# Layers as a pipeline over batches: a batch's attention blocks in 64 slots, with the preceding batch's feed-forward and adapter among them, and the gate by Tanh

## The chip, the cores and the metric

One core of a Trainium2 chip runs the whole program in one launch. The metric is the device time of that launch in microseconds. Engines work from queues of their own, in order, and wait for each other by semaphores: TensorE (PE), VectorE (DVE), ScalarE (ACT), GpSimd (POOL) and SyncE (SP), which here only issues DMAs.

## The reference

Four layers run on x of 16 batches x 512 rows x 512 columns (fp32):

```python
x = L0(x)                      # finite differences of A*f and B*f, f + dt*df, max with 0
# L1: transformer block, D 512, 16 heads of 32, feed-forward 2048
x = ln(x) * (1 + scale[b]) + shift[b]            # adaptive norm, scale and shift from the time step
q, k, v = x @ Wq + bq, x @ Wk + bk, x @ Wv + bv
s = q_h @ k_h.T / sqrt(32) + attention_bias[b, h] ; s = where(mask[b], -inf, s)   # 16 x 512 x 512 each batch
x = x + softmax(s) @ v @ Wo + bo
h = ln(x) * g2 + beta2
a = h @ W1 + b1
x = x + (a * sigmoid(1.702 * a)) @ W2 + b2
# L2: adapter: 512 -> 128, exact gelu, the batch's expert 128 x 128, 128 -> 512, residual, norm, gamma, beta
# L3: rotation of neighbouring columns by theta[b] and phi[b]
```

The attention bias alone is 268 MB that has to be read.

## The kernel before, in words

`field_step` computes L0 for all batches and writes x1 to HBM. `prepare` computes the scale and shift rows, the angles and the expert's row numbers. Neither is changed in its work. `layers` then runs L1 to L3, batch after batch; it is where the change lies.

A product in `layers` is split in three: both factors are held as a high part (rounded to fp32r) and a low part (what is left), and three fp32r matmuls of 512 columns add high x high, high x low and low x high (`split_product`, L840). So a product of a 128 x 512 factor with a 512 x 512 one is 12 matmuls, called a group here. A high part is made by ScalarE (a copy), a low part by VectorE (a subtraction). Weights are loaded in each batch anew, by SyncE, 256 KB at a time, and split too: `split_hi` on ScalarE (L683), `split_lo` on GpSimd (L619), here in chunks of 128 x 1024, with four raw buffers and four split ones, two of which lie in V and a stack.

A batch has these stages, one after the other:
- Input: adaptive norm on VectorE (`adapt`), turn into xT by TensorE (`turn`, L849: 16 transposes of 128 x 128), Q and K of the first head group, V.
- Attention: 4 head groups of 16 blocks; a block is one head and 128 queries. `score_block` (L909, L910) is a matmul with the stacked parts of Q and K and one that adds the mask; `score_step` on VectorE (L1098, L1099) adds the bias, which a DMA has put into `prob`, and takes the row's extreme; `exp` on ScalarE (L692) writes back with the sum; `turn_block` (L921) turns the block in 4 transposes; ScalarE copies it out of PSUM (L713); `pv` (L944) multiplies four blocks with V. At the end of a group the inverse sums are turned (`turn_scales`) and multiplied in. Q and K of the later groups are made in pieces of 2 matmuls between blocks (`qk_piece`, L885). Scores run 7 blocks ahead of turns (S_LEAD), exps 6. Scores, turned blocks, projections and contexts have two PSUM banks each; the four banks of the feed-forward sum are the same as those of scores and turned blocks, so attention and feed-forward can't be in flight together.
- Output product O with residual and norm (L1161, L490 to L494; the root is GpSimd's, L624), turn, high and low parts (L794, L686, L1070).
- Feed-forward: 16 chunks of 128 columns; `ff1` and `ff2` are a group each, the gate is one ScalarE operation (L804, Gelu_apprx_sigmoid with the bias from PSUM), then high part (L808) and low part (L1174). Meanwhile VectorE adapts the next batch's input.
- Tail: y (L1194), turn, down, gelu (L826), expert (L1037), up (L1043), the next batch's turns, Q, K and V among them; norm, gamma, beta (L1224, L1225) and rotation (L1230, L1235) on VectorE, store.

ScalarE changes its function tables three times a batch (L760, L782, L826). GpSimd adds the row biases bo, b2 and up_b to 128 x 2048 tiles (L644, L658, L670).

The orders are written out by hand in each engine's program. The lead of the loads is set by semaphore counts: a bias load of the next group follows the turn that frees its buffer, 16 blocks before it is used.

## Time and profile before

| | |
|---|---|
| three runs | 4783.8, 4788.75, 4789.75 us, median 4788.75 |
| profiled execution | span 4771.2 us from the first to the last instruction; the page gives no other time of it |
| TensorE busy | 4186.0 us (88%), 25480 matmuls |
| VectorE, ScalarE, GpSimd busy | 2611.2 (55%), 2466.4 (52%), 1289.7 (27%) |
| mean granted TensorE clock | 0.955 |
| read from HBM, written | 527.20 MB, 33.62 MB |
| chain that ended last | PE 56%, DVE 11%, SPq 7%, ACT 6%, issue 5% |

Busy is the time in which an engine has at least one instruction under way; matmul ends are modelled, so the time from one start to the next tells more of TensorE than its busy time. The chain goes back from the last instruction to what released each step. [...]

### The profile page before, as it was taken

Reading aid. Unit: us, or ns where it says so; the run is one execution under the profiler, and the core shown is the slowest. Engines: PE = TensorE matmul, PEld = TensorE weight load, DVE = VectorE, ACT = ScalarE, POOL = GpSimd, SP = SyncE. Lnnn points to the kernel's source line nnn. Section 1 sums busy time; section 2 is a strip of 40 time slices with the busy share of each in tenths; the row PEclk is TensorE's granted clock in tenths of the full one; section 3 lists DMA queues with packets and bytes.
Section 4 is the critical chain, followed back from the end, with each engine's and each line's share of the span. In section 5 each row is a group of like instructions: output and inputs, shape, how many; then the busy total and the mean of one; then the engine's idle time right before and its main releaser. Section 6 shows DMA issues by size and latency. Waiting matters only on the chain.

```text
span 4771.2 us, 70346 instructions
## 1 busy us (share of the span) xinstructions
PE 4186.0 (88%) x25480; PEld 3020.1 (63%) x25720; DVE 2611.2 (55%) x5784; ACT 2466.4 (52%) x4664; POOL 1289.7 (27%) x653
## 2 busy tenths in 40 slices
PE   6994898989889888988889898988889898988887
PEld 3442676766667676766667676766667676766665
DVE  8993546364554546364554546364555536464553
ACT  0001746456473746456473746456473746556472
POOL 0001141423223141423323141423324141423313
PEclk9996999999999999999999999999999999999998
DMA  3224636455363636445363636455363636445361
GB/s 123 107 98 139 186 126 200 135 151 166 110 194 107 186 126 199 135 144 173 110 189 111 186 126 200 135 147 165 106 195 113 182 130 183 145 129 183 98 185 45
DMA packets 530310, 700.10 MB, mean 147 GB/s; under 512 B 45216, under 2 KB 250832, under 8 KB 529968
## 3 DMA queue, kind: packets, MB, share of 16 engines
q1 hardware_dynamic: 512560, 660.98, 45.4%
q10 hardware_dynamic: 16896, 33.56, 1.8%
q8 instruction: 209, 3.42, 0.3%
q14 instruction: 133, 1.09, 0.1%
q0 software_dynamic: 512, 1.05, 0.1%
HBM read 527.20 MB, written 33.62 MB: 118 GB/s over the span
## 4 chain that ended last, share of the span: by engine, by line
PE 56%; DVE 11%; SPq 7%; ACT 6%; issue 5%; DMA 3%; POOL 3%; another core or an unknown queue 0%; POOLq 0%; DVEq 0%; ACTq 0%
PE bank L840 34%; SPq L535 6%; PE bank L921 5%; PE bank L885 5%; PE bank L909 4%; PE bank L944 4%; PE bank L910 2%; DVE prob L1099 2%; DMA stack<-parts 2%; DVE parts L1174 2%; DMA V<-in_L_cond_W 1%; ACT probT L713 1%; ACT prob L692 1%; DVE parts L1084 1%; PE bank L849 1%
## 5 line engine op out<-in xcount | busy, mean ns | idle before, releaser
L619 POOL TENSOR_TENSOR w<-w_raw,w 128x1024 fp32r<-128x1024 f32 x240 | 580.6, 2419 | 2033.8 <-ACT w L683 1902.3
L692 ACT ACTIVATE prob<-prob,low 128x512 f32<-128x512 f32 x1024 | 736.7, 719 | 166.0 <-DVE low L1099 166.0
L1174 DVE TENSOR_TENSOR parts<-gel,parts 128x512 fp32r<-128x512 f32 x256 | 261.5, 1021 | 893.6 <-ACT parts L808 893.6
L713 ACT ACTIVATE probT<-bank 128x512 f32<-128x512 f32 x1024 | 608.3, 594 | 244.3 <-PE bank L921 229.5
L921 PE MATMUL bank<-ident,prob 128*128 128x128 f32 x4096 | 638.7, 280 | 96.4 <-ACT probT L713 67.9
L1099 DVE CUSTOM_DVE_ANT_0 prob<-bank,prob 128x512 f32<-128x512 f32 x1024 | 696.8, 681 | 0.0
L921 PEld LDWEIGHTS bank<-ident,prob 128*128 128x128 f32 x4096 | 500.9, 144 | 204.3 <-issue 77.2
L909 PE MATMUL bank<-stack 128*128 128x512 f32 x1024 | 485.2, 476 | 101.1 <-DMA stack<-parts 54.5
L1098 DVE COPY fence<-cur 128x1 f32<-128x1 f32 x1024 | 155.7, 152 | 664.4 <-PE bank L910 325.7
L619 POOL TENSOR_TENSOR stack<-V,stack 128x1024 fp32r<-128x1024 f32 x144 | 352.0, 2446 | 597.3 <-ACT stack L683 593.4
L840 PE MATMUL bank<-xT,stack 128*128 128x512 f32 x1920 | 490.1, 404 | 24.9 <-DVE xT L1070 13.9
L885 PE MATMUL bank<-xT,w 128*128 128x512 f32 x1152 | 419.5, 466 | 59.0 <-POOL w L619 59.0
L840 PEld LDWEIGHTS bank<-xT,stack 128*128 128x128 f32 x1920 | 360.0, 191 | 140.2 <-DVE xT L1070 34.1
L804 ACT ACTIVATE gel<-bank,b_col 128x512 f32<-128x512 f32 x256 | 176.1, 688 | 505.7 <-PE bank L840 505.7
L840 PE MATMUL bank<-xT,w 128*128 128x512 f32 x1536 | 379.7, 396 | 0.0
L683 ACT ACTIVATE w<-w_raw 128x1024 fp32r<-128x1024 f32 x240 | 253.9, 1058 | 242.3 <-PE bank L840 219.7
L840 PE MATMUL bank<-w,parts 128*128 128x512 f32 x1536 | 372.2, 393 | 6.3 <-DVE parts L1174 6.3
L840 PE MATMUL bank<-stack,parts 128*128 128x512 f32 x1536 | 373.6, 392 | 0.0
L840 PE MATMUL bank<-w,xT 128*128 128x512 f32 x1536 | 369.5, 398 | 1.8
L840 PEld LDWEIGHTS bank<-w,parts 128*128 128x128 f32 x1536 | 287.2, 188 | 77.4 <-DVE parts L1174 13.3
L840 PEld LDWEIGHTS bank<-w,xT 128*128 128x128 f32 x1536 | 286.2, 188 | 78.6 <-DVE xT L1110 8.8
L840 PEld LDWEIGHTS bank<-xT,w 128*128 128x128 f32 x1536 | 288.3, 188 | 68.5
(174 smaller groups left out, 5809.9 us busy)
## 6 DMA issues: line engine op xcount, KB each, us to landing
prob<-in_fside_Bx16xSxS SPq DMA_DIRECT2D x512, 512.0 KB, 4.9
stack<-parts SPq DMA_DIRECT2D x1024, 128.0 KB, 2.4
V<-in_L_cond_W SPq DMA_DIRECT2D x256, 256.0 KB, 3.6
w_raw<-in_L_cond_W SPq DMA_DIRECT2D x256, 256.0 KB, 2.9
field<-in_x SPq DMA_DIRECT2D x16, 1024.0 KB, 5.4
x<-total ACTq DMA_DIRECT2D x16, 1024.0 KB, 5.9
xin<-x SPq DMA_DIRECT2D x16, 1024.0 KB, 5.6
w_raw<-in_L_cond_Wv SPq DMA_DIRECT2D x64, 256.0 KB, 2.8
```

Source lines behind the costliest of these rows:

```text
L535: sp.dma_start(stack[g % 2][DH * quad:DH * (quad + 1), j, :, :].bitcast(F32), parts[DH * j:DH * (j + 1), q:q + step + 1:step, :].bitcast(F ...
L619: pool.tensor_tensor(w[s][:, 1, :], w_raw[s], w[s][:, 0, :].bitcast(F32), ALU.subtract).then_inc(w_lo[s], 1)
L683: act.activation(w[s][:, 0, :], w_raw[s], ACT.Copy).then_inc(w_hi[s], 1)
L692: act.activation(prob[:, i, :], prob[:, i, :], ACT.Exp, bias=low[:, i:i + 1], scale=-1.0, accum_out=total[:, g % 2, i:i + 1]).then_inc(exp ...
L713: act.activation(probT[:, i % 8, :], turned[e % 2][:], ACT.Copy).then_inc(turned_copied[e % 2], 1)
L840: mm = t.matmul(dst, stat(hs, k), mov(hm, k), start=start and n == 0, stop=stop and n == count - 1)
L885: mm = t.matmul(proj[c][:], weight(0, hs)[:, KB * c + k, :], xT[hm][:, k, :], start=n == 0, stop=n == len(QK_TERMS) - 1)
L909: t.matmul(score[i % 2][:], stack[g % 2][:, j, 0, q * P:(q + 1) * P], stack[g % 2][:, j, 1, :], start=True, stop=False)
L921: mm = t.transpose(turned[e % 2][:, k * P:(k + 1) * P], prob[:, i, k * P:(k + 1) * P], ident[:])
L944: mm = t.matmul(context[g % 2][DH * j:DH * (j + 1), q * P:(q + 1) * P], V[:, k, P * g + DH * j:P * g + DH * (j + 1)], probT[:, HG * (q % 2 ...
L1099: v.tensor_tensor_reduce(prob[:, i, :], score[i % 2][:], prob[:, i, :], -1.0, MIN_START, ALU.add, ALU.min, low[:, i:i + 1]).then_inc(score ...
L1174: v.tensor_tensor(parts[:, 2 * (f % 2) + 1, :], gel[:, f % 2, :], parts[:, 2 * (f % 2), :].bitcast(F32), ALU.subtract).then_inc(g_lo, 1)
```

## The change

`layers` is written anew; the arithmetic stays but for the gate.

- **Slots.** An engine's program is a loop over n = 0 to 16 and slots s = 0 to 63. Slot t = 64 n + s turns attention block t (one of batch n); the score of block t + 3 (LEAD) is made at its start and the exp of block t + 2 (EXP_LEAD). At fixed slots of pass n the groups of batch n - 1 (O, turn, feed-forward, tail) and of batch n + 1 (norm, turn, first Q and K, V) are put between score and turn. Pass 0 has no n - 1, pass 16 no attention.
- **PSUM.** Four banks `sums` serve O, x, z and y turns, feed-forward sum, V, down, expert and up; one bank each is left for projections, scores, turned blocks and context.
- **Weights** in units of 128 x 512 (two raw buffers, a ring of six split ones). The split of unit m stands one slot after the release of unit m - 6, its load follows the low part of unit m - 2.
- **Bias** loads for two blocks, issued at odd slots, 7 blocks ahead; `prob` holds 8 blocks, `stack` is single.
- **Gate.** VectorE takes (a + b1) / 2 from PSUM, ScalarE Tanh(1.702 of it), VectorE (tanh + 1) x half; high and low parts as before, into `gparts` of their own.
- **Tail.** gamma and beta go from VectorE to GpSimd; the store from ScalarE's queue to SyncE's. The mask is made in four parts. The high parts of O's and the feed-forward's factor have tiles of their own (`zT`); xin is double.

The blocks below are, in order, constants, banks, SyncE's loads, ScalarE's splits, TensorE's slot, gate, gamma and beta.

```diff
+SLOTS = 64
+LEAD, EXP_LEAD = 3, 2
+PROBS, TURNED = 8, 6
+RING, RAWS = 6, 2
+QK_AT = ((51, 52), (0, 1), (14, 15), (31, 33))
+CTX_SCALE_AT, CTX_LAST_AT, O_AT = 2, 3, 5
+Z_TURN_AT = 10
+FF_AT = 13
+STATS_AT, ADAPT_AT, LOAD_X_AT, EXPERT_AT = 18, 26, 11, 20
+Y_AT, X_TURN_AT, Y_TURN_AT = 47, 49, 51
+DOWN_AT, EXPERT_MM_AT, UP_AT = 53, 54, 55
+V_AT = (53, 54, 57, 58)
+NORM_AT, ROTATE_AT = 57, 63
+CTX_AT = 60
+def ff1_slot(f):
+    return FF_AT if f == 0 else FF_AT + 2 + 2 * f - 1
+def ff2_slot(f):
+    return FF_AT + 2 + 2 * f + 2 if f < NF - 1 else Y_AT
+def split_slot(m):
+    return UNITS[m - RING][1] + 1 if m >= RING else -3
...
-        proj, score, turned, context = bank[0:2], bank[2:4], bank[4:6], bank[6:8]
-        turns = bank[6:8] + bank[2:4]
-        ff_sum = bank[2:6]
+        sums, proj, score, turned, context = bank[0:4], bank[4], bank[5], bank[6], bank[7]
...
+                def next_units(slot):
+                    for m in range(RAWS, len(UNITS)):
+                        if split_slot(m - RAWS) == slot:
+                            sp.wait_ge(w_lo, m - RAWS + 1)
+                            load_unit(sp, m)
...
+                def split_hi(slot):
+                    for m in range(len(UNITS)):
+                        if split_slot(m) == slot:
+                            act.wait_ge(raw_in[m % RAWS], 16 * (m // RAWS + 1))
+                            if m >= RING:
+                                await_release(m - RING)
+                            act.activation(w[m % RING][:, 0, :], raw[m % RAWS][:], ACT.Copy).then_inc(w_hi, 1)
...
+                        if t + LEAD < BLOCKS:
+                            score_block(t + LEAD)
+                        if s % 16 == 0 and 0 < t <= BLOCKS:
+                            turn_scales(t // 16 - 1)
...
+                        if t < BLOCKS:
+                            turn_block(t)
+                        if s % 4 == 1 and 5 <= t <= BLOCKS + 1:
+                            pv(t // 4 - 1)
...
-                        act.activation(gel[:, s, :], proj[s][:], ACT.Gelu_apprx_sigmoid, bias=col["b1"][:, f:f + 1]).then_inc(proj_read[s], 1)
+                                    act.activation(gel[:, 0, :], gel[:, 1, :], ACT.Tanh, scale=1.702).then_inc(f_tanh, 1)
+                            v.tensor_scalar(gel[:, 1, :], proj[:], col["b1"][:, f:f + 1], 0.5, ALU.add, ALU.mult).then_inc(f_wide, 1)
+                            v.scalar_tensor_tensor(gel[:, 1, :], gel[:, 0, :], 1.0, gel[:, 1, :], ALU.add, ALU.mult).then_inc(f_gel, 1)
...
-                    link(v.tensor_tensor(res[:], res[:], bcast(row["gamma"]), ALU.mult))
-                    link(v.tensor_tensor(res[:], res[:], bcast(row["beta"]), ALU.add))
+                                pool.wait_ge(normed, 2 * a + 1)
+                                pool.tensor_tensor(tok[:], tok[:], bcast(row["gamma"]), ALU.mult).then_inc(normed, 1)
+                                pool.wait_ge(normed, 2 * a + 2)
+                                pool.tensor_tensor(tok[:], tok[:], bcast(row["beta"]), ALU.add).then_inc(affine, 1)
```

Weight units are released in this order, with the slot: O's four at 8; W1's at 13, 16, 18, ... 44; W2's at 17, 19, ... 45 and 47; Q and K at 0 and 1, 14 and 15, 31 and 33, 51 and 52; V's four at 58. In ScalarE's slot the order is: copy of scales, exp, copy of the turned block, Q's or K's high part, context, z, gate, y, gelu, x, V, split. In VectorE's: score step, context scaling, inverse, Q or K, O and norm, low part, bias and half, gate, input statistics and norm, tail (y, y's low parts, down, expert, up, norm, rotation), mask, context's low part.

## Rows read from the trace of the kernel before

**Rows 1.** Page, part 1: busy us (share) xinstructions.

```profile
PE 4186.0 (88%) x25480; PEld 3020.1 (63%) x25720; DVE 2611.2 (55%) x5784; ACT 2466.4 (52%) x4664; POOL 1289.7 (27%) x653
```

**Rows 2.** The chain that ended last: start us, us, what.

```profile
877.19 9.35 PE bank L840 x39
...
4614.20 1.01 PE bank L944 x32
...
4642.55 9.33 PE bank L840 x39
...
4730.32 2.50 DVE tok L1194 x4
...
4758.45 2.30 DVE res L1225
...
4762.23 4.22 DVE res L1235 x4
```

**Rows 3.** Windows: stretch, length, busy (count) PE PEld DVE ACT POOL, clock, DMA, GB/s.

```profile
560.00:600.00 40.00, 32.29 (x308) 23.99 (x309) 20.34 (x62) 25.25 (x50) 9.88 (x7) 1.00 0.24 80
...
856.00:882.00 26.00, 19.98 (x84) 15.37 (x84) 12.41 (x29) 11.88 (x17) 11.32 (x8) 0.93 0.61 191
882.00:964.00 82.00, 81.61 (x353) 65.91 (x352) 28.14 (x44) 33.59 (x43) 39.01 (x19) 1.00 0.40 131
964.00:1005.00 41.00, 32.36 (x134) 23.09 (x133) 31.92 (x51) 13.22 (x20) 13.62 (x9) 0.96 0.31 77
1005.00:1122.00 117.00, 103.77 (x974) 73.62 (x989) 67.91 (x222) 92.02 (x211) 16.49 (x7) 0.96 0.61 187
```

**Rows 4.** Timeline, TensorE and VectorE in attention: start us, us, engine, line, operation.

```profile
4602.18 0.48 PE L909 MATMUL bank<-stack 128*128 128x512 f32 x1
...
4602.93 0.15 DVE L1098 COPY fence<-cur 128x1 f32<-128x1 f32 x1
...
4603.08 0.48 PE L909 MATMUL bank<-stack 128*128 128x512 f32 x1
...
4603.61 0.08 DVE L1099 DVE_READ_ACCUMULATOR2_ANT low<- 128x1 f32 x1
```

**Rows 5.** Timeline, TensorE: feed-forward groups, then a turn and up.

```profile
883.56 2.97 PE L840 MATMUL bank<-xT,w 128*128 128x512 f32 x12
...
889.12 2.97 PE L840 MATMUL bank<-xT,w 128*128 128x512 f32 x12
...
967.51 2.72 PE L849 MATMUL bank<-ident,tok 128*128 128x128 f32 x16 [2.58 <-DVE tok L1194]
...
978.75 3.10 PE L1043 MATMUL bank<-up_T,wide 128*128 128x512 f32 x6 [1.31 <-DVE wide L1209]
```

**Rows 6.** Timeline, ScalarE in attention.

```profile
1032.33 0.71 ACT L692 ACTIVATE prob<-prob,low 128x512 f32<-128x512 f32 x1
...
1033.70 0.71 ACT L692 ACTIVATE prob<-prob,low 128x512 f32<-128x512 f32 x1
```

**Rows 7.** Groups by line: xcount | busy us, mean ns of one | idle before.

```profile
L804 ACT ACTIVATE gel<-bank,b_col 128x512 f32<-128x512 f32 x256 | 176.1, 688 | 505.7 <-PE bank L840 505.7
...
L1079 DVE TENSOR_SCALAR wide<-bank,bq_col 128x512 f32<-128x512 f32 x64 | 47.9, 748 | 7.7 <-PE bank L840 7.7
```

**Rows 8.** Timeline, GpSimd and VectorE around 1020 us.

```profile
1017.01 2.37 POOL L619 TENSOR_TENSOR w<-w_raw,w 128x1024 fp32r<-128x1024 f32 x1 [9.37 <-ACT w L683]
1019.34 4.51 POOL L644 TENSOR_TENSOR xin<-xin,bo_row 128x2048 f32<-128x2048 f32 x1
...
1019.65 4.76 DVE L1084 TENSOR_TENSOR parts<-wide,parts 128x512 fp32r<-128x512 f32 x1
```

**Rows 9.** Page, part 6: DMA issues, KB each, median us to landing.

```profile
w_raw<-in_L_cond_W SPq DMA_DIRECT2D x256, 256.0 KB, 2.9
```

**Rows 10.** Groups by line, ScalarE: a table load.

```profile
L760 ACT ACT_TABLE_LOAD x15 | 19.2, 1283 | 0.3
```

**Rows 11.** Timeline, TensorE: the first scores.

```profile
461.12 0.85 PE L909 MATMUL bank<-stack 128*128 128x512 f32 x2
```

More of the change, by code:

```diff
@@ L833, in _, with products @@
             @block.tensor
[L834 to L835 removed]
+            def _(te):
+                filled = {"qk": 0, "ff": 0}
+                def products(dst, stat, mov, ks, start, stop):
                     n, count = 0, 3 * len(ks)
@@ new lines, in o_fill @@
+                def o_fill(a, q):
+                    held = [unit("o", a, k) for k in range(KB)]
+                    if q == 0:
+                        te.wait_ge(ctx_lo, G * a + G)
+                        if a:
+                            te.wait_ge(up_read, TB * a)
+                        te.wait_ge(v_copied, TB * min(a + 2, B))
+                    mm = products(sums[q][:], lambda h, k: zT[h][:, k, q * P:(q + 1) * P], lambda h, k: held[k][:, h, :], range(KB), True, True)
+                    mm.then_inc(o_full, 1)
@@ new lines, in ff1, with ff2 @@
+                def ff1(a, f):
+                    held = unit("w1", a, f)
+                    if f == 0:
+                        te.wait_ge(z_lo, KB * a + KB)
+                    await_proj()
+                    mm = products(proj[:], lambda h, k: blocks(held[:, h, :])[:, k, :], lambda h, k: zT[h][:, k, :], range(KB), True, True)
+                    mm.then_inc(f_full, 1)
+                    filled["ff"] += 1
+                def ff2(a, f):
+                    held = unit("w2", a, f)
+                    te.wait_ge(g_lo, NF * a + f + 1)
+                    for q in range(TB):
+                        mm = products(sums[q][:], lambda h, _: gparts[:, f % 2, h, q * P:(q + 1) * P], lambda h, _: held[:, h, :], range(1),
+                                      f == 0, f == NF - 1)
+                    mm.then_inc(ff2_done, 1)
@@ new lines, in tail @@
+                def tail(a, c, s):
+                    if s == DOWN_AT:
+                        for k in range(KB):
+                            te.wait_ge(y_lo, KB * a + k + 1)
+                            mm = products(sums[0][:], lambda h, k: down[h][:, k, :], lambda h, k: zT[h][:, k, :], (k,), k == 0, k == KB - 1)
+                        mm.then_inc(down_full, 1)
+                    if s == EXPERT_MM_AT:
+                        te.wait_ge(hid_ready, a + 1)
+                        te.wait_ge(sel_in, 16 * (a + 1))
+                        te.matmul(sums[0][:], sel_T[:], gel[:, 0, :], start=True, stop=True).then_inc(expert_full, 1)
+                    if s in (UP_AT, UP_AT + 1):
+                        if s == UP_AT:
+                            te.wait_ge(mixed, a + 1)
+                        for q in (2 * (s - UP_AT), 2 * (s - UP_AT) + 1):
+                            if c < B and q in (1, 2):
+                                te.wait_ge(v_copied, TB * c + q)
+                            te.matmul(sums[q][:], gel[:, 1, q * P:(q + 1) * P], up_T[:], start=True, stop=True).then_inc(up_full, 1)
```

1234 lines of the change are left out of this document (591 added, 643 removed).

## The prediction

> **What bounds the kernel now.** I read the busy shares first [rows 1]: TensorE is busy 4186.0 of 4771.2 us, no other engine over 55%. The chain that ended last has one piece that returns with every batch, the first long run of feed-forward products: at 877.19 us in batch 1, at 4642.55 in batch 15 [rows 2]. So a batch takes (4642.55 - 877.19) / 14 = 269.0 us, and 16 of them are nine tenths of the span. The windows of one batch [rows 3] show what it consists of: feed-forward, 82 us with TensorE full; attention, 117 us with 103.8 busy; between them two short stages (normalise and turn; tail with adapter, turns, Q, K, V) with 20.0 of 26 and 32.4 of 41 busy.
>
> Busy time counts overlapping ends, so I build TensorE's need from start to start. One attention block is a score, a mask add and a turn: 4602.18 to 4603.08, 0.90 us [rows 4]. The value product of four blocks is 1.01 [rows 2]. A group of 12 products of 512 columns is (889.12 - 883.56) / 2 = 2.78 us; a turn of 16 pieces 2.7; a full-precision product of two instructions 3.10 / 3 = 1.03 [rows 5]. A batch has 64 blocks (57.6), 16 value products (16.2), 4 turns of scales (4 x 0.35 = 1.4), 49 groups (8 Q and K, 4 V, 4 O, 1 down, 32 feed-forward: 136.2), three turns (8.1), expert and up (5 x 1.03 = 5.2): 224.7 us. Of 269.0, 44.3 are waits and cold clock. That is all the change can win: 16 x 44 = 700 us.
>
> **The mixed stretch (slots 13 to 46).** The change lays out 64 slots of one block each and puts the preceding batch's groups into them. In these 34 slots stand 31 feed-forward groups and 4 Q or K groups: 34 x 0.90 + 9 x 1.01 + 2 x 0.35 + 35 x 2.78 = 137.7 us. Does something else bind? A filled slot lasts 0.90 + 2.78 = 3.7 us, a pair 7.4. ScalarE in a pair: two times exp, accumulator read and copy, 1.37 from start to start [rows 6]; Tanh, high part and two weight splits, each at most 0.69 [rows 7]: 5.5 us. VectorE: two score steps (4602.93 to 4603.69, 0.8 with its semaphore [rows 4]), bias and half, gate, low part at 0.75 each [rows 7], at most three operations of an adaptation, 2.2: 6.1. Scores, turned blocks and projections have one bank each now; that costs nothing here, since 2.78 us of products lie between two uses. The low part is finished a slot before its product. I take the stretch as TensorE-bound.
>
> GpSimd can stand in VectorE's way: a low part whose two inputs lie in SBUF took 4.76 us, from just after GpSimd began a bias add of 4.51 until its end [rows 8]. A split of a weight unit is half of the 2.37 in the same rows, so about 1.25, and a low part waits no longer than that, within the slack.
>
> **The other 30 slots (47 to 63, then 0 to 12)** hold 224.7 - 137.7 = 87.0 us of TensorE work and all serial steps. I lay them out one after the other by the same durations. An empty slot can't be shorter than 1.6 us: the next score waits for the step on the last one, 0.75 until that starts (4602.18 to 4602.93 [rows 4]) and 0.8 of its own. TensorE loses:
> - Slots 47 to 51, 5 us. Four adds of y, 2.5 us [rows 2], are queued on VectorE before the next score step: 2.2. The turns of y need the four banks that x's turns hold until copied and subtracted: 2.8.
> - Slots 52 to 54, 4 us. y's low parts are queued behind Q's low part and K's bias; then the expert product waits for Gelu, itself behind the copy of slot 53 and a table load (1.28 [rows 10]).
> - Slots 59 and 60, 11 us. The four O units are all split in slot 59, since the four V units before them are released together in 58, but there are two raw buffers. ScalarE does two and waits for the third, all exps and copies behind it: GpSimd is in gamma and beta (two adds or multiplies of 4.5 us, the size of the one in rows 8), then come its low part (1.25), SyncE's load (2.9 to landing [rows 9]; 3.3 taken, for a busy queue), the high part (0.6), and the last of it once more for the fourth.
> - Slots 61 to 63, 3.5 us. ScalarE catches up at 2.1 us a slot, since the context's high parts stand there too.
> - Slots 63 to 1, 2 us. The rotation is 5.7 us of VectorE (4760.75 to 4766.45 [rows 2]) ahead of the next score step, with Q's bias behind it.
> - Slots 2 to 5, 3 us: empty slots and the last context.
> - Slots 9 to 13, 11 us. Again four units are split in one slot (9): some 5 us of wait on ScalarE with z's high parts behind it; then GpSimd's 4.5 us add of b2 blocks z's low parts, as in rows 8.
>
> Together 39.5: 137.7 + 87.0 + 39.5 = 264.2. The clock: in 856:882 it is 0.93 on average [rows 3], so 3.6 us at half rate, 1.8 lost. The gap at 59 and z's turn again stand before dense work: +2. Waits that I did not list, 0 to 6: +2. So 268 us a batch against 269.0: what the overlap wins in attention is lost where the work is sparse.
>
> **The ends.** The first score stands at 461 us [rows 11]; six weight units through two buffers add some 4. The first pass has attention alone: 16 times 6.75 (three slots of 1.6, one of 1.95) = 108, Q and K of later groups 12, x's turns, Q, K and V of the next batch 17, buffer waits 10, and 8 for bias loads that are issued only 7 blocks ahead (estimate: twice the size of a weight load, so 5 us to landing): 155. The last pass has feed-forward alone: 5 up to slot 5, O 11, z 16, feed-forward 91.5, tail 41 as now (4730.3 to 4771.2) and 4.4 more, as gamma and beta cost 2 x 4.5 on GpSimd against 2 x 2.3 on VectorE [rows 2, 8]: 169. Sum: 465 + 155 + 15 x 268 + 169 = 4809 us of span. The span before is 4771.2, the median of its runs 4788.75, 17.5 more; I add that: 4826, so **4825 us**. With P for the period the time is 806.5 + 15 P; it equals today's at P = 265.5. Fill and drain together cost 324 where a period costs 269.
>
> **The gate by Tanh** gives VectorE 256 x 2 operations of 0.75 (24 us a batch, hidden in the slack above) and takes nothing from TensorE. Bounds: 0 to 1 us for each of a batch's 16 chunks. The exponential has 15 table loads at L760 in 16 batches [rows 10]: the first found its set loaded by the preparation's Tanh. So Tanh between exps should load nothing.
>
> **Rivals.**
> 1. *Faster: the splits hardly stall.* If ScalarE's wait at slots 59 and 9 goes, 11 + 5 us: P = 252, 4587 us. If only the part behind gamma and beta goes, 5 us: P = 263, 4752 us. It decides from P below 265.5, 2.5 us from my value. For it: my losses are many small estimates. Against it: with two buffers the third unit can't be there before a low part and a load, 1.25 + 2.9 us.
> 2. [...]
> 3. *The clock falls in empty slots.* Those 16 would grow by 0.7 us each: P = 279, 4992 us. Against it: in 560:600 TensorE had gaps at nearly every block (busy 32.3 of 40) and the clock stayed 1.00 [rows 3]. [...]
> 4. *Tanh and exp need different table sets*: two loads of 1.28 + 0.3 in a pair of slots make ScalarE 8.7 of 7.4 us, 1.3 x 16: P = 289, 5142 us. The load missing in the first batch speaks against it. [...]
>
> **How the numbers follow.** Forecast (P 265 to 271; 4780 to 4872) 0.50, rival 1 0.30, rival 2 0.14, rivals 3 and 4 0.03 each. A measurement of this kernel tells 0.2% (10 us, 0.6 us of P) from no change. Faster: rival 1 and a tenth of the forecast, 0.35; same 0.08; slower 0.57. The range takes in the near half of rival 1 and the near part of rival 2: 4660 to 4990.
>
> **What would show it.** TensorE's period between the first feed-forward groups of two batches; no idle over 0.3 us in slots 13 to 46; ScalarE waiting 8 to 10 us for a weight load once a batch, behind two GpSimd operations of 4.5 us; a two-input VectorE operation of over 3 us beside the add of b2. I am wrong if the waits at the splits are missing, if filled slots last over 4 us, or if table loads number hundreds.

## The result, and the profile after

The change makes the kernel slower: 4940.74 us, median of 4 runs (4936.5 to 4945.6), against 4786.27 before (4 runs), ratio 1.0335, 95% interval 1.0314 to 1.0356. The forecast was 4825. Its direction was right, its range holds the time, its size is a quarter of what came: +39 us over that median where +154 were measured.

The page's first part, of the kernel after, beside [rows 1]:

```profile
span 4943.8 us, 72563 instructions
PE 4197.9 (85%) x25315; PEld 3075.7 (62%) x25720; DVE 2912.8 (59%) x6296; ACT 2416.5 (49%) x5064; POOL 1550.6 (31%) x1069
```

TensorE is busy about as long as before (4186.0 us), while the span has grown by 172.6 us: the time in which it has nothing under way rose from 585 to 746 us, which is 161 of the 173 us. Its busy time holds stretches at half clock in both kernels: in windows of 2 us the granted clock, as a share of the full one, is mostly 1.00, and 0.50 in 870:872 before and in 1738:1750 after (the mean over the span is 0.955 before, 0.935 after). "Half clock" and "full clock" stand for these two values. The profiled execution took 4945.61 us, 1.8 more than its span. TensorE's timeline at the first feed-forward group of batches 0, 14 and 15 (start, duration; the idle time before it in brackets):

```profile
703.02 4.91 PE L824 MATMUL bank<-zT,w 128*128 128x512 f32 x12 [1.12 <-issue]
...
4574.15 4.72 PE L824 MATMUL bank<-zT,w 128*128 128x512 f32 x12 [1.11 <-issue]
...
4806.58 4.57 PE L824 MATMUL bank<-zT,w 128*128 128x512 f32 x12 [11.27 <-issue]
```

So the period is (4574.15 - 703.02) / 14 = 276.5 us, where [rows 2] gave 269.0. And the same twelve products take 4.6 to 4.9 us here, not 2.8, at a granted clock of 0.58, 0.61 and 0.63 (703.0:708.0, 4574.1:4578.9, 4806.5:4811.2). Windows of one pass (slots 0 to 13, 14 to 46, 47 to 60, 61 to 63), columns as in [rows 3]:

```profile
1475.20:1538.15 62.95, 46.95 (x312) 34.63 (x316) 36.17 (x84) 28.83 (x61) 15.32 (x11) 0.84 0.53 159
1538.15:1674.98 136.83, 135.72 (x858) 106.44 (x871) 81.52 (x188) 80.39 (x171) 49.98 (x39) 1.00 0.57 159
1674.98:1735.69 60.71, 51.89 (x318) 38.37 (x322) 34.08 (x91) 30.98 (x68) 22.40 (x13) 0.94 0.35 104
1735.69:1754.04 18.35, 6.83 (x53) 4.29 (x52) 9.15 (x17) 8.39 (x18) 8.97 (x5) 0.63 0.56 157
```

The mixed stretch is full of TensorE at full clock (135.7 of 136.8). The waits stand mainly in the first and the last window, at clocks of 0.84 and 0.63, and what they wait for is to be seen in the timelines. Around slots 59 to 61, ScalarE, GpSimd, SyncE and TensorE:

```profile
1735.03 1.17 ACT L691 ACTIVATE w<-raw 128x512 fp32r<-128x512 f32 x2
1743.30 0.63 ACT L691 ACTIVATE w<-raw 128x512 fp32r<-128x512 f32 x1 [7.09 <-DMA raw<-in_L_cond_Wo]
1744.80 0.63 ACT L691 ACTIVATE w<-raw 128x512 fp32r<-128x512 f32 x1 [0.88 <-DMA raw<-in_L_cond_Wo]
...
1730.08 4.59 POOL L658 TENSOR_TENSOR tok<-tok,gamma_row 128x2048 f32<-128x2048 f32 x1 [1.98 <-DVE tok L1023]
1734.75 4.57 POOL L660 TENSOR_TENSOR tok<-tok,beta_row 128x2048 f32<-128x2048 f32 x1
1739.29 2.84 POOL L616 TENSOR_TENSOR w<-raw,w 128x512 fp32r<-128x512 f32 x2
...
1740.76 1.74 SPq L507 DMA_DIRECT2D raw<-in_L_cond_Wo  x2
...
1746.76 1.08 PE L886 MATMUL bank<-ident,prob 128*128 128x128 f32 x4 [10.34 <-ACT probT L707]
1747.78 1.94 PE L907 MATMUL bank<-probT,V_last 128*32 128x128 f32 x32
```

ScalarE splits two units and stands 7.1 us before the third. The low parts of the first two wait on GpSimd until beta's 4.57 us end at 1739.3; only then is the raw buffer free, the load goes out at 1740.8 and is split at 1743.3. Behind the splits in ScalarE's queue stands the copy of a turned block, and for that TensorE waits 10.34 us. The turn and value product that follow run at half clock: 1.08 and 1.94 us at 0.50 in 1746.70:1749.72, where the same two took 0.60 and 1.08 at 1.00 from 1601.51 on. (Records of matmuls overlap: the turn lasts 1.08 and the product starts 1.02 after it.)

At slots 9 to 12 (ScalarE, GpSimd, VectorE, TensorE):

```profile
1519.44 1.40 ACT L691 ACTIVATE w<-raw 128x512 fp32r<-128x512 f32 x2 [5.99 <-DMA raw<-in_L_cond_W]
...
1522.60 4.52 POOL L644 TENSOR_TENSOR res<-res,b_row 128x2048 f32<-128x2048 f32 x1
...
1523.39 4.87 DVE L1114 TENSOR_TENSOR zT<-gel,zT 128x512 fp32r<-128x512 f32 x2 [7.05 <-ACT zT L781]
...
1528.99 0.79 PE L877 MATMUL bank<-stack 128*128 128x512 f32 x1 [1.88 <-DVE low L1065]
...
1531.36 5.42 PE L824 MATMUL bank<-zT,w 128*128 128x512 f32 x12 [1.13 <-issue]
```

Here are three things that the prediction named: a wait of 6.0 us for a raw buffer, two low parts of z that take 4.87 instead of 1.4 beside the add of b2, and a first group at half clock (5.42 us, clock 0.52 in 1531.30:1536.80).

The starts of the scores give the length of each slot (slot t starts with the score of block t + 3). Averaged over the 14 full periods, in us, with the layout behind the forecast on the first line:

| slots | 0-1 | 2-4 | 5-8 | 9-12 | 13 | 14-46 | 47-51 | 52-54 | 55-58 | 59-61 | 62-63 | sum |
|---|---|---|---|---|---|---|---|---|---|---|---|---|
| layout | 11.6 | 5.4 | 16.0 | 16.8 | 5.9 | 133.0 | 21.7 | 18.7 | 14.7 | 16.4 | 3.3 | 263.5 |
| after | 13.3 | 5.0 | 16.5 | 18.3 | 8.7 | 136.9 | 22.8 | 18.6 | 14.7 | 17.1 | 4.4 | 276.2 |
| e1 spread | 12.7 | 5.0 | 16.6 | 12.1 | 8.9 | 137.1 | 22.6 | 18.6 | 14.7 | 7.8 | 4.9 | 261.0 |
| e16 warm | 11.4 | 5.0 | 16.5 | 18.5 | 7.4 | 136.8 | 21.5 | 18.6 | 14.7 | 15.9 | 4.8 | 271.3 |
| e18 best | 13.2 | 5.0 | 16.5 | 10.0 | 7.4 | 138.0 | 21.6 | 18.6 | 14.7 | 7.8 | 4.1 | 256.9 |

(The first line divides the forecast's sum by slots. The recorded text gives totals and the losses of some slots alone, so only parts of the line can be checked against it, such as 137.7 - 4.69 = 133.0 for slots 14 to 46; it ends 0.7 below the 264.2 of the text.)

### The profile page after: what moved, and what is told of

Its sections match the earlier page's. It is cut to its first block, busy times and chain, and to the rows that moved or that the text cites. A ratio compares the mean times of both kernels' runs of the same rounds, so it can differ in the third digit from the quotient of the medians.

```text
span 4943.8 us, 72563 instructions
## 1 busy us (share of the span) xinstructions
PE 4197.9 (85%) x25315; PEld 3075.7 (62%) x25720; DVE 2912.8 (59%) x6296; ACT 2416.5 (49%) x5064; POOL 1550.6 (31%) x1069
## 4 chain that ended last, share of the span: by engine, by line
PE 58%; DVE 12%; POOL 5%; ACT 4%; issue 4%; another core or an unknown queue 4%; DMA 4%; SPq 1%; POOLq 0%; ACTq 0%; DVEq 0%
PE bank L824 42%; PE bank L886 6%; PE bank L877 4%; PE bank L907 3%; DVE prob L1065 3%; POOL w L616 2%; PE bank L878 2%; POOL tok L658 1%; POOL tok L660 1%; DMA raw<-in_L_cond_W 1%; DVE zT L1114 1%; ACT probT L707 1%; DVE stats L511 1%; DMA stack<-parts 1%
## 5 line engine op out<-in xcount | busy, mean ns | idle before, releaser
L616 POOL TENSOR_TENSOR w<-raw,w 128x512 fp32r<-128x512 f32 x768 | 1031.8, 1348 | 2362.6 <-ACT w L691 2361.4
L886 PE MATMUL bank<-ident,prob 128*128 128x128 f32 x4096 | 646.1, 282 | 303.6 <-ACT probT L707 281.7
L824 PE MATMUL bank<-zT,w 128*128 128x512 f32 x3072 | 828.1, 420 | 29.0 <-issue 28.1
L824 PE MATMUL bank<-w,gparts 128*128 128x512 f32 x3072 | 791.7, 406 | 13.2 <-DVE gparts L1120 13.2
L886 PEld LDWEIGHTS bank<-ident,prob 128*128 128x128 f32 x4096 | 520.7, 146 | 450.9 <-ACT prob L699 288.3
L824 PEld LDWEIGHTS bank<-zT,w 128*128 128x128 f32 x3072 | 597.1, 196 | 166.3 <-issue 36.9
L824 PEld LDWEIGHTS bank<-w,gparts 128*128 128x128 f32 x3072 | 578.7, 189 | 133.8 <-POOL w L616 11.1
L691 ACT ACTIVATE w<-raw 128x512 fp32r<-128x512 f32 x768 | 474.5, 625 | 338.1 <-DMA raw<-in_L_cond_W 133.0
L824 PE MATMUL bank<-xT,w 128*128 128x512 f32 x1536 | 421.2, 426 | 7.5 <-DVE xT L1041 4.0
L824 PEld LDWEIGHTS bank<-xT,w 128*128 128x128 f32 x1536 | 307.2, 204 | 87.9 <-issue 18.7
L878 PE MATMUL bank<-mask_add,mask_eye 128*128 128x512 bf16 x619 | 253.4, 409 | 0.0
L1129 DVE SCALAR_TENSOR_TENSOR gel<-gel 128x512 f32<-128x512 f32 x256 | 237.2, 927 | 11.7 <-ACT gel L788 11.2
L1120 DVE TENSOR_TENSOR gparts<-gel,gparts 128x512 fp32r<-128x512 f32 x256 | 216.4, 845 | 11.2 <-ACT gparts L793 11.2
```

Of the source, the lines that this page charges most:

```text
L616: pool.tensor_tensor(w[m % RING][:, 1, :], raw[m % RAWS][:], w[m % RING][:, 0, :].bitcast(F32), ALU.subtract).then_inc(w_lo, 1)
L691: act.activation(w[m % RING][:, 0, :], raw[m % RAWS][:], ACT.Copy).then_inc(w_hi, 1)
L824: mm = te.matmul(dst, stat(hs, k), mov(hm, k), start=start and n == 0, stop=stop and n == count - 1)
L878: te.matmul(score[:], mask_eye[:], mask_add[:, q, :], start=False, stop=True).then_inc(score_full, 1)
L886: mm = te.transpose(turned[:, k * P:(k + 1) * P], prob[:, m % PROBS, k * P:(k + 1) * P], ident[:])
L1120: v.tensor_tensor(gparts[:, f % 2, 1, :], gel[:, 1, :], gparts[:, f % 2, 0, :].bitcast(F32), ALU.subtract).then_inc(g_lo, 1)
```

## The experiments

All medians of 4 to 10 runs; the kernel before, run beside them, had medians from 4782.8 to 4790.8. P is the batch period, read from the one profiled execution of each run. Ratios are against the kernel before, with their 95% intervals. The edits are shown shortened: conditions are drawn together, and helper lines and waits that go with them are left out.

### The bursts of weight splits

**e1.** The splits that fall together get slots of their own.

```diff
+                if kind == "o" and s == 59: at = SLOTS * n + (61, 62, 65, 66)[k]
+                elif name == ("w1", b, 0) and s == 1: at = SLOTS * n + 3
+                elif name == ("q", b, 2) and s == 2: at = SLOTS * n + 4
+            if s == 9 and n: at = SLOTS * n + (9, 9, 12, 13)[same]
```

> The weight splits that fall together are spread: the four O units of slot 59 go to slots 61, 62, 65 and 66, the first W1 unit of the next batch to its slot 3 and the third Q unit to 4, and the four that fall on slot 9 to slots 9, 9, 12 and 13. Nothing else changes. The kernel after has a batch period of 276.5 us; slots 9 to 12 of it take 18.3 us, slot 13 8.7 us, slots 59 to 61 17.1 us. Theory A (the stalls of the scheme are the bursts of weight splits on two raw buffers): the waits of 7.1 and 6.0 us for a raw transfer go, the slots 59 to 61 fall to about 10 and 9 to 12 to about 12, the period to 262 to 266 us, and the time to 4730 to 4790 us. Rival B (another wait, GpSimd's adds of gamma, beta and b2 or VectorE's norm, ends as late as the burst does): the period stays within 3 us of 276.5 and the time within 45 us of 4941.

Measured: 4713.99 us, 0.9846 (0.9826 to 0.9866), P 261.0. Slots 59 to 61 fall by 9.3 us, 9 to 12 by 6.2. It is theory A, and 16 us better than its range. The few lines turn the change from 3.4% slower into 1.5% faster. TensorE's waits over the whole run, after and then e1 (us in total, times, longest):

```profile
PE bank L886 <- ACT probT L707: 281.7, 100, 10.5
PE bank L877 <- DVE low L1065: 148.3, 186, 2.7
```

```profile
PE bank L902 <- DVE low L1090: 170.3, 198, 3.1
PE bank L911 <- ACT probT L732: 62.2, 87, 2.4
```

The wait for the copies of turned blocks (L886, in e1 L911) goes from 281.7 to 62.2 us; the wait for the score's step stays, and grows by 22 us.

**e5.** Only the part at slot 59.

```diff
-            if s == 9 and n: at = SLOTS * n + (9, 9, 12, 13)[same]
```

> Of the spreading that took the time to 4714 us only the part at slot 59 is kept (the O units at slots 61, 62, 65, 66, the first W1 unit at 3, the third Q unit at 4); the four units of slot 9 stay together. Theory A (two bursts, each with its own wait, that add): slots 59 to 61 take 7.8 us as in the spread kernel, slots 9 to 12 the 18.3 us of the kernel after; the period is 276.2 - 9.3 = 267 us and the time 4790 to 4815 us. Rival B (one wait is only moved to the other: the O units of slots 65 and 66 hold the two raw buffers and slot 9 waits longer): slots 9 to 12 take over 20 us and the time is over 4830 us.

Measured: 4793.57 us, 1.0028 (1.0014 to 1.0043), P 266.0; slots 59 to 61 take 7.80, 9 to 12 18.04. The two bursts add, theory A.

**e4.** Four raw buffers in place of two.

```diff
-RING, RAWS = 6, 2
+RING, RAWS = 5, 4
```

> Four raw weight buffers in place of two, for which the ring of split weights has five slots in place of six. Theory A (the bursts wait for the second of two raw buffers): the waits of ScalarE for a raw transfer, 7.1 us at slot 59 and 6.0 us at slot 9, fall to under 1 us, the period from 276.5 to 268 to 272, the time to 4810 to 4880 us; less than by spreading, since GpSimd's four low parts of a burst still take their 5 us. Rival B (the ring's release ends the wait rather than the raw buffer, and a ring of five releases later): the period rises by 3 us or more, the time to 4990 us or more.

Measured: 4804.16 us, 1.004 (1.0024 to 1.0056), P 266.5. A, and 6 us better than its range: 59 to 61 take 8.4, 9 to 12 14.4, but 62 and 63 10.2 in place of 4.4. ScalarE splits the four units without a wait; it is TensorE that now waits in slot 63, for the loads of the stack (over the whole run 105.2 us in 22 waits, against 17.3 in the kernel after). TensorE and SyncE in one pass:

```profile
1721.61 0.77 PE L877 MATMUL bank<-stack 128*128 128x512 f32 x1 [6.23 <-DMA stack<-parts]
...
1716.07 0.37 SPq L503 DMA_DIRECT2D raw<-in_L_cond_Wk  x1
1716.54 2.52 SPq L555 DMA_DIRECT2D stack<-parts  x4
```

The stack's loads go out right behind the last of four weight loads in SyncE's queue, of which each stands until a low part is done; that this order makes them late is read from the trace, no run moves them. More buffers, with a ring shorter by one, give 9.7 of the 15.2 us that a better order gives.

**e12.** gamma and beta on VectorE, slots 58 and 59, as they were before the change; no other edit.

```diff
-                                pool.tensor_tensor(tok[:], tok[:], bcast(row["gamma"]), ALU.mult).then_inc(normed, 1)
-                                pool.tensor_tensor(tok[:], tok[:], bcast(row["beta"]), ALU.add).then_inc(affine, 1)
+                    if s == NORM_AT + 1: link(v.tensor_tensor(tok[:], tok[:], bcast(row["gamma"]), ALU.mult))
+                    if s == NORM_AT + 2: link(v.tensor_tensor(tok[:], tok[:], bcast(row["beta"]), ALU.add))
```

> The kernel after with gamma and beta on VectorE, in slots 58 and 59, in place of GpSimd in slot 57. The prediction held that GpSimd's two operations of 4.5 us stand ahead of its low parts and put 5 us on the wait of slots 59 and 60. Theory A (they do): slots 59 to 61 fall from 17.1 to 12 us or less, and some 1 to 3 us come on in slots 58 to 61 for two operations of 2.3 us on VectorE ahead of its score steps; the period falls by 2 to 5 us, the time to 4865 to 4910. Rival B (the wait is that of four units through two raw buffers alone): slots 59 to 61 stay over 15 us, the rest grows, the time is 4940 to 4990.

Measured: 4895.13 us, 1.0231 (1.0213 to 1.0248), P 273.8, slots 59 to 61 14.1. Theory A for the time, but those slots fall by 3.0 us, not to 12 or less; the prediction had 5. So 3.0 of the 9.3 us that e1 takes out there stand behind gamma and beta.

**e11.** The add of b2 at slot 14, in the kernel after.

```diff
-                            if s == Z_TURN_AT:
+                            if s == 14:
                                 pool.wait_ge(z_ready, a + 1)
                                 pool.tensor_tensor(res[:], res[:], bcast(row["b2"]), ALU.add).then_inc(res_biased, 1)
```

> The kernel after with one edit, GpSimd's add of b2 from slot 10 to slot 14. The prediction counted 11 us of waits for slots 9 to 13, some 5 for the four splits of one slot and the rest for the low parts of z that this add blocks. Theory A (the two waits add): slots 9 to 12 fall from 18.3 to 14 to 16 us, the time by 35 to 65 us to 4875 to 4905. Rival B (the add is hidden beside the burst of splits, and only the longer of the two counts; in the spread kernel this edit gave 1.2 us a batch): within 1.2 us a batch, the time 4920 to 4945 us.

Measured: 4927.56 us, 1.0303 (1.0286 to 1.0321), P 274.75. Slots 9 to 12 fall by 2.4, 13 to 45 rise by 1.2: between the two, nearer to B (P falls by 1.5).

**e6.** The same edit in the spread kernel.

> The spread kernel (4714 us, period 261.0 us) with GpSimd's add of b2 (4.5 us over 128x2048) moved from slot 10, where VectorE takes the low parts of z (two of them took 4.87 us together with it), to slot 14. Theory A (the two engines disturb each other, and slot 12 waits for z's parts): the low parts take 1.7 us for two, slots 9 to 12 fall from 12.0 to 8 to 9.5 us, the period to 258 to 259 and the time to 4670 to 4690 us. Rival B (the same 4.5 us fall on VectorE's gate and scores at slot 14, where TensorE waits for them, or z's turns wait for something else): the time stays within 15 us of 4714.

Measured: 4704.6 us, 0.9839 (0.9816 to 0.9863), P 259.8. z's low parts take 0.69 us each again:

```profile
1467.27 0.69 DVE L1140 TENSOR_TENSOR zT<-gel,zT 128x512 fp32r<-128x512 f32 x1 [0.74 <-ACT zT L807]
1468.60 0.69 DVE L1140 TENSOR_TENSOR zT<-gel,zT 128x512 fp32r<-128x512 f32 x1 [0.64 <-ACT zT L807]
```

Slots 9 to 12 fall from 12.1 to 10.0, but 13 to 45 rise by 1.1: the block is gone as A says, the price is given back in part as B says. The time is B's (9 us under 4714); A's 4670 to 4690 is not reached.

### Gate and tables

**e3.** The product of (tanh + 1) and half is left out.

```diff
-                            v.scalar_tensor_tensor(gel[:, 1, :], gel[:, 0, :], 1.0, gel[:, 1, :], ALU.add, ALU.mult).then_inc(f_gel, 1)
+                            v.sem_inc(f_gel, 1)
```

> Left out: VectorE's product of (tanh + 1) and half the input, 0.93 us for each of 32 gates a batch; what follows it reads the half alone. Theory A (the stretch of slots 14 to 45, 135.3 us, is bound by TensorE, and its gate is hidden): time within 15 us of 4941, period within 1 us of 276.5. Rival B (VectorE's queue of gates, steps of the scores and low parts sets that stretch): 32 x 0.93 = 30 us less a batch of VectorE, of which 10 us or more show in the period, so that the time falls by 150 us or more.

Measured: 4942.22 us, 1.0319 (1.0298 to 1.034), P 276.2, slots 14 to 45 135.33 as in the kernel after. Theory A. (The expectation counts 32 gates a batch; there are 16, so 14.9 us of VectorE a batch went, not 30.)

**e9.** The other function in Tanh's place; the gate's value differs.

```diff
-                                    act.activation(gel[:, 0, :], gel[:, 1, :], ACT.Tanh, scale=1.702).then_inc(f_tanh, 1)
+                                    act.activation(gel[:, 0, :], gel[:, 1, :], ACT.Gelu_apprx_sigmoid).then_inc(f_tanh, 1)
```

> The kernel after with the other gelu function, the one that the kernel before uses, in the place of Tanh, on the same input and with the same product behind it (so the gate's value differs). The kernel after has 15 table loads beside the exponentials and 16 beside the gelu of the adapter, 1.28 us each, none beside Tanh. Theory A (Tanh was taken to save table loads, and they would be on the path): 32 more loads a batch, 41 us of ScalarE, and slots 14 to 45 grow from 135 us by 20 us or more a batch, the time to 5250 us or more. Rival B (ScalarE has the room: it is busy 74 of 130 us in that stretch, 115 with the loads): the loads appear, but the stretch grows by under 3 us and the time stays under 4990 us. Rival C (no loads appear at all): time within 15 us of 4941.

Measured: 4944.24 us, 1.0339 (1.0316 to 1.0362), P 275.9. ScalarE's table loads, after and then e9:

```profile
L800 ACT ACT_TABLE_LOAD x16 | 20.5, 1283 | 0.3
L699 ACT ACT_TABLE_LOAD x15 | 19.2, 1283 | 0.3
```

```profile
L699 ACT ACT_TABLE_LOAD x255 | 327.2, 1283 | 4.5
L788 ACT ACT_TABLE_LOAD x241 | 309.2, 1283 | 4.4
L800 ACT ACT_TABLE_LOAD x16 | 20.5, 1283 | 0.3
```

Rival B: 481 more loads, 617 us of ScalarE, and no time. So the Tanh does avoid the loads, as the prediction read from the 15 loads of [rows 10], and it buys nothing here: ScalarE has the room. No load stands at L788, the Tanh, in the kernel after. In the kernel before, the one load at L347, the preparation's Tanh, starts at 391.72, and the first exp, at 451.44, has none ahead of it. A load takes 1.283 us and costs little beside: the idle before it is 0.02 us on average (4.5 us for 255), where rival 4 had 0.3, and at 1551.02 in e9 a load of 1.28 is followed at 1552.31 by the next operation.

### The clock

**e2.** Added products that nothing reads, in the waits.

```diff
+WARM = {61: 40, 11: 20, 12: 12}
+                        if a >= 0 and s in WARM:
+                            await_proj()
+                            for _ in range(WARM[s]): te.matmul(proj[:], xT[0][:, 0, 0:P], xT[0][:, 0, :], start=True, stop=True)
```

> Added: products into a bank of TensorE that nothing reads, 40 in slot 61 and 20 and 12 in slots 11 and 12 of each pass with a feed-forward, so that TensorE is busy where it waited. [...] Rival B (the low clock falls into waits and costs nothing): the period stays or grows by up to 5 us, since the added products stand ahead of the needed ones; the time is 4930 to 5020 us.

Measured: 4919.14 us, 1.0281 (1.0256 to 1.0306), P 273.9. Faster with 72 products more a pass, but by 2.3 us a batch and 22 us in all. That is outside B's range, and under the 3 to 8 us a batch and 45 to 120 us in all of theory A, by which the low clock over these waits (0.50 in 1520:1536 of the kernel after) costs time in the slots behind them. Slot 13 did not move (8.68): its group was still at a low clock, 4.59 us at 1524.35 with 0.61 granted.

**e10.** In e6, products just ahead of the stretches at half clock.

```diff
+WARM = {("first", 13): 6, ("turn", 12): 10, ("first", 51): 9, ("last", 61): 9, ("last", 62): 3}
```

"First" stands behind the slot's score, "turn" ahead of its turn, "last" at its end.

> The kernel with spread splits and the b2 add at slot 14 (4704.6 us, period 259.8) with added products that nothing reads, in the gaps of 1.5 to 2.4 us that stand before the cold stretches of its trace: 6 before the first W1 group (slot 13), 10 before the turn of slot 12, 9 before x's turns (slot 51), 9 and 3 at the ends of slots 61 and 62. In that kernel 102 us of six periods are at half clock, TensorE busy in 87 of them, so 7.3 us a batch are lost to it by arithmetic. Theory A (the cold clock is a cost on the path where groups are behind it): half or more comes back, 3.5 to 7 us a batch, the time 4600 to 4655 us. Rival B (the low clock falls where VectorE and ScalarE set the pace, and the added products take as much as they give): 0 to 2 us a batch, the time 4675 to 4710 us.

Measured: 4715.01 us, 0.9857 (0.984 to 0.9873), P 261.5: 10 us slower than e6 and P up by 1.7, outside both expectations. Slot 13 fell by 1.8, 47 to 51 by 1.5, and slots 15 and 16 rose by 4.2. TensorE, ScalarE and SyncE there:

```profile
1489.23 0.47 PE L910 MATMUL bank<-stack 128*128 128x512 f32 x1 [0.70 <-DMA stack<-parts]
...
1492.28 0.63 PE L926 MATMUL bank<-ident,scales 128*128 128x128 f32 x4 [2.35 <-ACT probT L734]
1492.66 4.59 PE L851 MATMUL bank<-zT,w 128*128 128x512 f32 x12
...
1489.28 0.63 ACT L749 ACTIVATE parts<-wide 128x512 fp32r<-128x512 f32 x1 [4.02 <-DMA stack<-parts]
...
1469.86 5.16 SPq L582 DMA_DIRECT2D stack<-parts  x8
1475.06 0.59 SPq L524 DMA_DIRECT2D prob<-in_fside_Bx16xSxS  x1
1475.69 0.50 SPq L515 DMA_DIRECT2D xin<-x  x1
1476.23 0.50 SPq L589 DMA_DIRECT2D scale_row<-ada_rows  x1
...
1477.80 2.53 SPq L582 DMA_DIRECT2D stack<-parts  x4
```

The stack's loads for the next head group share SyncE's slots 9 to 12 with the loads of x, scale, shift and mask; once the group before them is faster, they are late. ScalarE waits 4.02 us for them, TensorE 0.70 for them and 2.35 for ScalarE's copy behind that wait, and the next group is at a low clock (4.59 us, 0.61 granted in 1492.66:1497.00). A new wait took the gain; e15 below tests it.

**e17.** In the kernel after, these loads alone moved.

```diff
-LOAD_X_AT, EXPERT_AT = 11, 20
+LOAD_X_AT, EXPERT_AT = 14, 20
```

> The kernel after with the loads of x, scale, shift and mask at slot 14 alone. Theory A (SyncE's queue is a part of the 8.25 us over the forecast): slots 13 to 16 fall by 1 us or more, the time by 15 us or more to 4925 or less. Rival B (slot 9's burst and z are later than the queue, so it is hidden): within 10 us of 4941.

Measured: 4935.75 us, 1.0312 (1.0286 to 1.0337), P 276.2: B for the period, but the first pass fell from 182.9 to 174.3 us. There nothing hides the stack's loads. The first pass of the kernel after, and of e17, at the same score:

```profile
509.57 0.60 PE L886 MATMUL bank<-ident,prob 128*128 128x128 f32 x4
516.34 0.77 PE L877 MATMUL bank<-stack 128*128 128x512 f32 x1 [6.17 <-DMA stack<-parts]
```

```profile
507.12 0.60 PE L886 MATMUL bank<-ident,prob 128*128 128x128 f32 x4
507.47 0.48 PE L877 MATMUL bank<-stack 128*128 128x512 f32 x1
```

**e16.** e17 with products in all the gaps.

```diff
+WARM = {("turn", 11): 20, ("turn", 12): 12, ("first", 13): 6, ("first", 51): 9, ("turn", 61): 40}
```

> The kernel after with the loads at slot 14 and added products in its gaps: 20 in slot 11, 12 in slot 12, 6 ahead of the first W1 group, 9 ahead of x's turns (slot 51), 40 in slot 61. Theory A (the 10 us a batch at half clock are mostly cost): the period is 4 to 7 us under that of the kernel with the loads moved alone, 60 to 110 us of the time. Rival B (the low clock lies mostly in waits): under 3 us a batch, 45 us.

Measured: 4871.31 us, 1.0183 (1.0158 to 1.0209), P 271.25: 4.9 us a batch and 64 us in all less than e17, theory A. Windows of e17 and then e16, the 66 us from the start of the same pass:

```profile
1465.50:1531.50 66.00, 50.01 (x325) 37.20 (x331) 37.22 (x89) 29.73 (x63) 15.33 (x11) 0.84 0.48 142
```

```profile
1457.00:1523.00 66.00, 57.58 (x382) 43.45 (x389) 39.35 (x94) 32.62 (x69) 16.58 (x12) 1.00 0.54 168
```

Over six periods, windows of 2 us, each weighted by its clock, have 208 us at half clock in e17 with TensorE busy in 121 of them, and 14 in e16 with 13. So (121 - 13) / 2 / 6 = 9.0 us a batch of lost speed were removed for a gain of 4.9: a bit over half of what the low clock cost by this sum was on the path.

### Towards a version that beats both

**e7.** In e6, the rotation's last four products at slots 0 and 1 of the next pass, the store at slot 3.

```diff
+                        if n >= 2 and s in (0, 1):
+                            rotate(n - 2, s)
-                        if s == 1 and n >= 2:
+                        if s == 3 and n >= 2:
```

> The kernel with spread splits and the b2 add at slot 14, and the four products that end the rotation (4.3 us of VectorE) moved from slot 63 to slots 0 and 1 of the next pass, two in each, the store of the output to slot 3. The two products that begin it stay. Theory A (the rotation stands ahead of a score's step on VectorE while the slots around it have no work for TensorE, so that it is late; beside the groups of slots 0 and 1 it is hidden): slots 62 to 1 take 3 to 5 us less a batch than in the kernel without this part, 45 to 75 us in all. Rival B (slots 0 and 1 wait for VectorE's halves of Q and K and for the scores, so the delay moves with the rotation): within 1 us a batch, 15 us in all.

Measured: 4723.79 us, 0.9876 (0.9851 to 0.99), P 261.6, 1.8 over e6. Slots 0 and 1 fall by 2.2, but 2 to 8 rise by 3.3: the sparse slots behind hide VectorE no better. Neither theory had it slower.

**e13.** In e6, gamma and beta on VectorE, as in e12.

> Gamma and beta on VectorE (slots 58 and 59) in the kernel with spread splits and the b2 add at slot 14, 4704.6 us. Here no burst waits for GpSimd, so only the other side is left: its adds held a mask operation of VectorE for 4.05 us in the trace after, against 4.6 us of new work on VectorE. Theory A (the mask operation and the rotation behind GpSimd's adds are the wait of slots 61 to 63): 1 to 3 us a batch less, the time 4660 to 4690. Rival B (VectorE's own 4.6 us stand ahead of its score steps): 1 to 4 us a batch more, 4720 to 4765 us.

Measured: 4693.04 us, 0.9818 (0.9801 to 0.9834), P 259.4: 0.4 us a batch, in the direction of A and below its range of 1 to 3 (the time ends 3 us above A's).

**e14.** In e13, the loads at slot 14.

> The kernel with spread splits, b2 at slot 14 and gamma and beta on VectorE (4693.0 us, period 259.4) with SyncE's loads of x, scale, shift and mask moved from slot 11 to slot 14, behind the loads of the stack for the second head group (slots 9 to 12). Theory A (that queue holds the stack and the bias loads behind it at slots 15 and 16, where these slots take 9.7 us against the 8.9 of their work): 0.5 to 1.5 us a batch less, the time 4670 to 4686. Rival B (nothing waits for it while the first W1 group is late anyway): within 8 us of 4693.

Measured: 4687.97 us, 0.9798 (0.9774 to 0.9822), P 259.6: B for the period, the first pass 10.9 us shorter.

**e15.** In e14, e10's added products.

> The same with loads at slot 14, and with the added products in the gaps of slots 12, 13, 51, 61 and 62, as in the run at 4715.0 us. There slot 13 fell by 1.8 us and slots 47 to 51 by 1.5, but slots 15 and 16 rose by 4.2. Theory A (the clock's price was handed on to SyncE's queue, and with the queue clear it comes back): 2.5 to 4 us a batch less than without the added products, the time 4625 to 4655. Rival B (something else, ScalarE's copies behind its splits, holds slots 15 and 16): they stay at 13 us, and the time is 4690 to 4715.

Measured: 4672.4 us, 0.9758 (0.9738 to 0.9777), P 259.1. Slots 14 to 45 stay at 136.4, so the queue's wait of e10 is gone as A says; but slots 59 to 61 rise by 2.1 and 0 to 1 by 1.3. It is 16 us under e14, between the two expectations.

**e18.** In e15, without the products at 61 and 62.

```diff
-WARM = {("first", 13): 6, ("turn", 12): 10, ("first", 51): 9, ("last", 61): 9, ("last", 62): 3}
+WARM = {("first", 13): 6, ("turn", 12): 10, ("first", 51): 9}
```

> The kernel at 4672.4 us (spread splits, b2 at 14, gamma and beta on VectorE, loads at 14, added products) without the added products of slots 61 and 62; those of slots 12, 13 and 51 stay. Theory A (the added products of 61 and 62 stand in the way of the scores of sparse slots, while those ahead of a group pay): slots 59 to 61 go back from 10.3 to 8.2 us and slots 0 and 1 from 13.6 to 12.3, slots 13 and 47 to 51 keep their gain, the period falls from 259.1 to 256 to 257, the time to 4630 to 4650. Rival B (the clock, warm at slot 13, only moves the wait to the same slots at the end of the pass): the period stays within 1 us of 259.1, the time at 4660 to 4690.

Measured: 4642.74 us, 0.9692 (0.9677 to 0.9708), P 256.9. Slots 59 to 61 are back at 7.8, though 0 and 1 stay at 13.2. Against e14 only the three sets of added products differ: 45 us and 2.7 us a batch for 25 products a pass. It is the fastest version: 3.1% under the kernel before and 6.0% under the change as it was made (4642.74 / 4940.74). Its page:

```profile
span 4641.6 us, 73830 instructions
PE 4212.7 (91%) x26120; PEld 3081.3 (66%) x26120; DVE 2933.6 (63%) x6328; ACT 2412.5 (52%) x5064; POOL 1407.1 (30%) x1037
```

## Why the prediction was right in kind and wrong in size

**Right.** The mixed stretch is TensorE-bound (135.7 of 136.8 us busy, clock 1.00), e3 and e9 take away and add work beside it and nothing moves. So rival 4 falls, and rival 2 too, by which the operations of the gate hold each other for 1 us in each of 16 chunks (P = 284). No run shows that microsecond: slots 14 to 46 took 136.9 us, 3.9 more than laid out for all of them. Rival 4's price falls too: e9 puts its loads in, and P is 275.9, where it had 289. Rival 3 falls: empty slots last 1.56 to 1.60 us, as laid out, and ten slots without a group, one after the other in the first pass, have TensorE busy for 13.4 of 17.2 us at the full clock (the columns of [rows 3]):

```profile
562.75:579.93 17.18, 13.37 (x126) 8.65 (x125) 8.72 (x32) 13.44 (x32) 1.46 (x1) 1.00 0.61 179
```

Scores and turned blocks go through single banks there, and the clock is 1.00.

The sparse slots give back what the overlap wins, in the places named. Of the signs, ScalarE's wait for a weight load is there, 7.1 and 6.0 us where 8 to 10 stood. The sizes there: the four O units of slots 59 and 60, 11 forecast, 9.3 taken out by e1; the burst of slot 9 with b2, 11 forecast, 8.3 taken out of slots 9 to 12 by e1 and e6 (1.1 of them come back in 13 to 45); gamma and beta's share of the first, 5 forecast, 3.0 in e12. Rival 1's numbers describe the spread kernel, not this one: P fell to 259.8 by taking those waits away, where it had 252.

**Wrong.** No case of the prediction, forecast or rival, had a period near 276; the wide range holds the time between them. The forecast had 4826.5 before rounding and the profiled execution 4945.6, 119 us more. By its own formula:

| term | forecast | measured | difference |
|---|---|---|---|
| start of the first pass (slot 0) | 465 | 469.1 | +4 |
| first pass | 155 | 182.9 | +28 |
| 14 periods | 268 each | 276.25 each | +116 |
| last period and last pass | 268 + 169 | 424.4 | -13 |
| outside the span | 17.5 | 1.8 | -16 |

(The very first score stands at 462.4; the forecast let the first pass begin with it, the measured rows with slot 0, the fourth score.) The four terms outside the 14 periods come to +3 together; that they cancel is luck. The miss is the period.

The step that failed is the size of three terms in the period's sum: "The clock ... +2", for which e16 gives 4.9; the 137.7 us of TensorE's need in the mixed stretch, 3.9 too small in slots 14 to 46; and "Waits that I did not list ... +2". The mechanism, overlap won in attention and lost again where work is sparse, was right.
- The clock. I built the layout from durations at full clock and then charged only what the kernel before lost at z's turn in one window. In the kernel after it is half in slots 61 and 62 (11.4 us a batch), 0 and 1 (3.2), 11 to 13 (14.9) and 48 to 51 (3.4), at and behind the waits, and hardly elsewhere in a period. In front of dense groups it costs work, not waiting: 5.42 us (clock 0.52) for the first W1 group, 4.57 (0.61) for K's group in slot 1, where Q's before it took 3.03 (1.00). In e16 the first W1 group took 3.02 (1.00). e16 gives back 4.9 us a batch over e17, 2.9 more than was charged, and the windows say that this is a little over half of the lost speed.
- The rest, 5.1 us, is what e16 (271.25) still has over 264.2 and the 2 for small waits: mostly slots for whose work the layout was too short (14 to 46, 136.9 for 133.0: 4.85 us for each of eight filled slots with a value product where I had 4.69; 0.6 to 0.7 more in each of slots 16 and 32, where scales are turned; 1.58 for slot 46, which has no group, where I had 0.90), and 9 to 13 and 62 to 63. A plain filled slot took 3.65 to 3.73, as forecast (3.7). These have no experiment of their own; that they are single causes of 0.2 to 0.7 us is read from the traces alone.
- The first pass. 8.7 of its 28 us are SyncE's queue in slots 9 to 12 (e17), a resource that stood in no term; the burst of slot 59 was in the forecast (10 us; e1 took 9.3 off this pass). The other 19 are open.
- The offset. It compared the span of one execution with the median of others. Here every execution of which time and span are on record took 1.8 us more than its span.

The chance of "faster" (0.35) rested on small losses being overestimates. They were near the mark one by one; what was missing in the period came on top, and all of it had one sign.

## What to carry to other kernels

When a schedule is laid out by hand, look first at what falls into the same slot: the weight splits of this one were released together and lined up in front of the copies that the critical engine waits for, and spreading them over free slots was worth 15 us of a 276 us period, where doubling the raw buffers gave 9.7. Price a wait before dense matmuls twice, once for itself and once for the group behind it at half clock (here 4.6 to 5.4 us for twelve products that take 2.8 at full clock, and 4.9 us a batch back in e16); and after each wait removed, look for the queue that is late next (here SyncE's, in e10 and, by its trace, in e4), since a gain can be hidden until that one is moved as well.

## What the runs showed of the hardware

- VectorE's mask operation, 128 x 512 bytes to bf16 with one input, takes longer beside a GpSimd operation too, 4.05 us beside the beta add. VectorE in the kernel after, beside the add of 1734.75 to 1739.32, and the same operation by line in after and in e13, where gamma and beta are VectorE's:

```profile
1735.56 4.05 DVE L523 TENSOR_SCALAR mask_add<-mask 128x512 bf16<-128x512 uint8 x1
...
L523 DVE TENSOR_SCALAR mask_add<-mask 128x512 bf16<-128x512 uint8 x64 | 91.8, 1438 | 0.0
```

```profile
L549 DVE TENSOR_SCALAR mask_add<-mask 128x512 bf16<-128x512 uint8 x64 | 26.7, 422 | 0.5
```

  1438 ns on average against 422. By what means GpSimd holds it is not shown. The score step, which reads one input from PSUM, took 0.68 beside the same add.
- Added matmuls that nothing reads shorten a kernel where they stand in a wait ahead of dense groups (e16 against e17, 64 us; e18 against e14, 45 us), and lengthen it in slots 61 and 62, which have no group (e15 against e18, 30 us). Why they cost there is not shown.
